# One stage of a two-layer transformer kernel: query products in row tiles, weighted values in column tiles, softmax divided ahead of the transposes, Silu by Tanh

### Which function is being tuned?

```python
# third block: layer 0 feed-forward, inputs of each product quantized in blocks of 32
gate = _mx_linear(x, w_gate); up = _mx_linear(x, w_up)
inter = jax.nn.silu(gate) * up
x = _layernorm(x + _mx_linear(inter, w_down))
# fourth block: layer 1 attention, 16 heads, q rank 192, latent 64, rope 64, v 128
q = (rmsnorm(x @ q_a_w, q_a_ln_w) @ q_b_w).reshape(B, T, 16, 192)
kv_raw = x @ kv_a_w
kv_latent = rmsnorm(kv_raw[..., :64], kv_a_ln_w)
k_rope = kv_raw[..., 64:].reshape(B, T, 16, 64)
kv = (kv_latent @ kv_b_w).reshape(B, T, 16, 256)
k = concatenate([kv[..., :128], k_rope], -1); v = kv[..., 128:]
probs = softmax(where(causal, q @ k^T / sqrt(192), min), -1)
x = _layernorm(x + (probs @ v).reshape(B, T, 2048) @ o_w)
```

### What does the change do?

Seven edits, six of them in the joined stage:

- Queries. A head's query product has 192 rows: 128 in one matmul and 64 in a second, the second padded with zero rows to 128. After, the 64 rows of two heads lie in the two halves of the partitions (`q_w`, `QT` and `QN` hold them twice), and the second matmuls come in pairs, on rows 0 to 63 and on rows 64 to 127, to two PSUM banks.
- Probabilities times latent. Before, four matmuls a group with the probabilities as weights and 65 columns moving; after, two with 64 columns of the latent as weights (each in its own half of the output partitions) and 256 columns of probabilities moving. The result is the heads' output already transposed, so the eight transposes of `turn_heads` are gone.
- Softmax. The sum now comes from Exp's accumulator; VectorE multiplies the 128x512 exponentials by the reciprocals before they are transposed, where it divided the 128x256 product after.
- Copies of the heads: four of 128x256, two on ScalarE and two on VectorE, where there were two of 128x512.
- Silu. ScalarE computes Tanh of half the gate, and VectorE (1 + tanh) * gate; the factor 1/2 is put into the scales of `w_up`.
- The order of the work on every engine is changed to suit, e.g. the first scores of the next batch come between the two halves of its queries.
- In the first stage the weights are placed in the new halves; the clearing of `q_w` is gone.

```diff
@@ TensorE
+            def queries(b, n):
                 pe.wait_ge(qn_copied, b + 1)
...
+                for odd in range(2):
+                    for j in range(4):
+                        pe.matmul(p_f[1 - odd][:, 128 * j:128 * j + 128], sh.q_w[:, 0, 8 * n + 4 * odd + j, :], QT[:, 0, :],
+                                  start=(j == 0), stop=False, skip_group_check=True)
                 for j in range(4):
-                    h = 4 * g + j
-                    pe.matmul(bank[:, 128 * j:128 * j + 128], sh.q_w[:, 0, h, :], QT[:, 0, :], start=True, stop=False)
-                    last = pe.matmul(bank[:, 128 * j:128 * j + 128], sh.q_w[:, 1, h, :], QT[:, 1, :],
-                                     start=False, stop=True)
+                    for odd in range(2):
+                        rows = slice(64 * odd, 64 * odd + 64)
+                        last = pe.matmul(p_f[1 - odd][:, 128 * j:128 * j + 128], sh.q_w[rows, 1, 8 * n + 4 * odd + j, :],
+                                         QT[rows, 1, :], start=False, stop=(j == 3), skip_group_check=True)
                 last.then_inc(q_ready, 1)
-            def turn_heads(b, n):
...
-                for k in range(4):
-                    last = pe.transpose(p_f[1 - n][:, 128 * k:128 * k + 128],
-                                        RN[:, 8 * n + 2 * k:8 * n + 2 * k + 2, :].rearrange("p h l -> p (h l)"),
-                                        sh.ident[:, :])
@@ turn_exps
-                pe.wait_ge(exp_done, n + 1)
+                pe.wait_ge(normed, n + 1)
@@ weigh
-                for j in range(4):
-                    last = pe.matmul(p_o[:, j, 0:LATENT + 1], PT[g % 2][:, j, :], LL[b % 2][:, LATENT:2 * LATENT + 1],
-                                     start=True, stop=True)
+                exps = PT[g % 2][:, :, :].rearrange("p (k o) s -> p k o s", o=2)
+                for odd in range(2):
+                    rows = slice(LATENT * odd, LATENT * (odd + 1))
+                    last = pe.matmul(p_o[rows, :, :], LL[b % 2][:, rows], exps[:, :, odd, :], start=True, stop=True)
@@ ups
-                    pe.wait_ge(silu_done, 2 * m + f + 1)
+                    pe.wait_ge(gated, 2 * m + f + 1)
@@ step of TensorE
                 if later:
                     queries(c + 1, 0)
                 if now:
                     weigh(c, 3)
-                if later:
-                    queries(c + 1, 1)
                 if inner:
                     down(c + 2)
                 if later:
-                    queries(c + 1, 2)
-                    queries(c + 1, 3)
                     scores(c + 1, 0)
-                if now:
-                    turn_heads(c, 0)
-                    turn_heads(c, 1)
-                if later:
+                    queries(c + 1, 1)
                     scores(c + 1, 1)
-                    turn_exps(c + 1, 0)
                 if now:
                     project(c)
+                if later:
+                    turn_exps(c + 1, 0)
@@ ScalarE
-                    act.activation(SG[f][:, :], p_m[f][:, :], ACT.Silu).then_inc(silu_done, 1)
+                    act.activation(SG[f][:, :], p_m[f][:, :], ACT.Tanh, scale=0.5).then_inc(tanh_done, 1)
...
+                act.activation(HT[:, 2 * g:2 * g + 2, :], p_o[:, :, :], ACT.Copy).then_inc(heads_act, 1)
...
                     last = act.activation(PQ[g % 2][:, j, :], p_s[g % 2][:, j, :], ACT.Exp,
-                                          bias=NM[b % 2][:, 4 * g + j:4 * g + j + 1])
+                                          bias=NM[b % 2][:, 4 * g + j:4 * g + j + 1],
+                                          accum_out=SM[g % 2][:, j:j + 1])
@@ VectorE
+                    dve.scalar_tensor_tensor(SG[f][:, :], SG[f][:, :], 1.0, p_m[f][:, :], ALU.add, ALU.mult).then_inc(gated, 1)
...
+                dve.tensor_copy(HT[:, 2 * g:2 * g + 2, :], p_o[:, :, :]).then_inc(heads_dve, 1)
...
-                dve.reciprocal(RD[:, :], p_o[:, :, LATENT]).then_inc(divide_steps, 1)
-                dve.wait_ge(divide_steps, 2 * n + 1)
-                dve.tensor_tensor(RN[:, 4 * g:4 * g + 4, :], p_o[:, :, 0:LATENT], broadcast_inner(RD[:, :], LATENT),
-                                  ALU.mult).then_inc(divide_steps, 1)
+                dve.reciprocal(RD[g % 2][:, :], SM[g % 2][:, :]).then_inc(inverted, 1)
+                dve.wait_ge(inverted, n + 1)
+                dve.tensor_tensor(PQ[g % 2][:, :, :], PQ[g % 2][:, :, :], broadcast_inner(RD[g % 2][:, :], 128),
+                                  ALU.mult).then_inc(normed, 1)
```

More of the change, by code:

```diff
@@ L610 @@
 PLACE_AT = (3, 4, 5, 6)
-IN_LOADS, OUT_LOADS = 6, 4
+IN_LOADS, OUT_LOADS = 8, 4
 LATENT, ROPE, NOPE, V_HEAD, Q_LORA = 64, 64, 128, 128, 192
@@ L694, in self_attention @@
         raw_loaded = [sem(f"raw_loaded{n}") for n in range(3)]
-        in_loaded, out_w_loaded, cleared = sem("in_loaded"), sem("out_w_loaded"), sem("cleared")
+        in_loaded, out_w_loaded = sem("in_loaded"), sem("out_w_loaded")
         out_loaded = sem("out_loaded")
@@ L883, in absorb @@
                         h = 8 * half + k
-                        last = pe.matmul(p_x[0:(128, 64)[c], 64 * k:64 * k + 64], AQN[:, h, 128 * c:min(128 * c + 128, Q_LORA)],
+                        at = slice(0, 128) if c == 0 else slice(64 * (k // 4), 64 * (k // 4) + 64)
+                        last = pe.matmul(p_x[at, 64 * k:64 * k + 64], AQN[:, h, 128 * c:min(128 * c + 128, Q_LORA)],
                                          AKT[:, h, :], start=True, stop=True)
@@ L1045, in quantize @@
                         wait(dve, mx_scaled, t)
-                    weight_step(dve, s, raw[n][:, HALF * k:HALF * (k + 1)], scratch).then_inc(quant_steps, 1)
+                    weight_step(dve, s, raw[n][:, HALF * k:HALF * (k + 1)], scratch,
+                                UP_SCALE if n == 1 else 1.0).then_inc(quant_steps, 1)
             def maxima(b, g):
@@ L1256, in load_weights @@
                     act.dma_start(ALN[:, 0:1], q_ln[0:128, :]).then_inc(in_loaded, 16)
-                    act.dma_start(ALN[0:64, 1:2], q_ln[128:192, :]).then_inc(in_loaded, 16)
+                    for copy in range(2):
+                        act.dma_start(ALN[64 * copy:64 * copy + 64, 1:2], q_ln[128:192, :]).then_inc(in_loaded, 16)
                     act.dma_start(AQR[:, 0], q_b_rope[0:128]).then_inc(in_loaded, 16)
-                    act.dma_start(AQR[0:64, 1], q_b_rope[128:192]).then_inc(in_loaded, 16)
+                    for copy in range(2):
+                        act.dma_start(AQR[64 * copy:64 * copy + 64, 1], q_b_rope[128:192]).then_inc(in_loaded, 16)
                 if b == 3:
@@ L1271, in load_weights @@
                                   mx_in[2].rearrange("(t p) i -> p t i", p=128)).then_inc(raw_loaded[2], 16)
-            rows = (slice(0, 128), slice(0, 64))
             def place_rope(b):
@@ L1279, in place_rope @@
                     act.wait_ge(in_loaded, 16 * IN_LOADS)
[L1280 to L1283, removed]
+                to = sh.q_w[:, c].rearrange("p (h o) c -> p h o c", o=2)[:, :, odd, 64 * odd:64 * odd + 64]
+                act.activation(to, AQR[:, c].rearrange("p (h o) c -> p h o c", o=2)[:, :, odd, :],
+                               ACT.Copy, scale=ALN[:, c:c + 1]).then_inc(rope_placed, 1)
             def place_absorbed(n, m):
@@ L1289, in place_absorbed @@
                     half, c = m // 2, m % 2
[L1290 to L1294, removed]
+                    parts_of = ((slice(0, 128), 0, 8),) if c == 0 else ((slice(0, 64), 0, 4), (slice(64, 128), 4, 4))
+                    for rows, first, heads in parts_of:
+                        to = sh.q_w[rows, c, 8 * half + first:8 * half + first + heads].rearrange("p (h o) c -> p h o c", o=2)
+                        source = p_x[rows, 64 * first:64 * (first + heads)].rearrange("p (h o l) -> p h o l", o=2, l=LATENT)
+                        for odd in range(2):
+                            last = act.activation(to[:, :, odd, 64 * (1 - odd):64 * (1 - odd) + 64], source[:, :, odd, :],
+                                                  ACT.Copy, scale=ALN[rows, c:c + 1])
                 else:
@@ L1386, with weight_step @@
 WEIGHT_BITS = 1
+UP_SCALE = 0.5
 WEIGHT_LARGEST = 6.0
-def weight_step(dve, s, x, w):
+def weight_step(dve, s, x, w, scale):
     to_grid = 1.5 * 2.0 ** (23 - WEIGHT_BITS)
@@ L1413, in weight_step @@
     if s == 9:
-        return dve.tensor_scalar(w["half"], w["top"], 0.5, None, ALU.mult)
+        return dve.tensor_scalar(w["half"], w["top"], 0.5 * scale, None, ALU.mult)
     return dve.tensor_scalar(w["rounded"], w["rounded"], WEIGHT_LARGEST / 2, -WEIGHT_LARGEST / 2, ALU.min, ALU.max)
@@ L1493, in mx_latent_attention @@
         QN = sb("la_qn", [S, 2 * 128], F32)
-        LL = [sb(f"la_ll{u}", [S, 2 * LATENT + 1], F32) for u in range(2)]
+        LL = [sb(f"la_ll{u}", [S, 2 * LATENT], F32) for u in range(2)]
         QT = sb("la_qt", [128, 2, S], F32)
@@ L1501, in mx_latent_attention @@
```

(129 more changed lines are left out.)

16 lines of the change are left out of this document (removed).

### What does the profiler show before the change?

How to read it: one execution, slowest core, us unless ns; L and a number is a source line. 1 busy time by engine, 2 the same in 40 slices (tenths; PEclk the granted TensorE clock), 3 DMA queues, 4 the chain that set the end, 5 groups by cost and what they waited for, 6 DMA issues and landing times. The chain is left out here.

```text
span 1250.8 us, 26560 instructions
## 1 busy us (share of the span) xinstructions
PE 1042.8 (83%) x9056; PEld 820.1 (66%) x9056; DVE 865.1 (69%) x2003; ACT 620.5 (50%) x1316; POOL 503.1 (40%) x959
## 2 busy tenths in 40 slices
PE   4768899838788459999999999999994888849997
PEld 3546666515555238999999999999982555526665
DVE  3468999437888457777777777777544788838886
ACT  2335556317888425444444444444331887835554
POOL 5357778733343223333333333333332343313332
PEclk8989999868999779999999999999996999979999
DMA  7789999444564340000010000000014354421111
GB/s 133 168 186 206 230 186 163 98 118 106 135 150 126 74 93 10 26 26 28 29 30 27 26 26 27 22 23 18 19 32 116 102 147 129 115 65 35 50 50 42
DMA packets 131383, 106.14 MB, mean 85 GB/s; under 512 B 16080, under 2 KB 123904, under 8 KB 131264
## 3 DMA queue, kind: packets, MB, share of 16 engines
q1 hardware_dynamic: 117952, 93.72, 32.0%
q10 hardware_dynamic: 11344, 8.72, 2.6%
q0 software_dynamic: 1968, 2.16, 1.1%
HBM read 64.71 MB, written 29.43 MB: 75 GB/s over the span
## 5 line engine op out<-in xcount | busy, mean ns | idle before, releaser
L389 DVE TENSOR_REDUCE ca_nm<-ca_p_s 128x2 f32<-128x512 f32 x256 | 168.4, 685 | 44.2 <-PE ca_p_s L298 42.1
L529 ACT ACTIVATE ca_pt<-ca_p_e 128x512 f32<-128x512 f32 x256 | 139.3, 594 | 9.9 <-PE ca_p_e L318 4.1
L318 PE MATMUL ca_p_e<-ca_qs,ca_ks 128*128 128x256 bf16 x512 | 99.8, 277 | 52.4 <-ACT ca_pt L529 50.5
L298 PE MATMUL ca_p_s<-ca_ks,ca_qs 96*128 96x256 bf16 x512 | 103.1, 286 | 31.3 <-DMA ca_ks<-k_stack 30.9
L1895 ACT ACTIVATE la_pq<-la_p_s,la_nm 128x128 f32<-128x128 f32 x256 | 73.2, 368 | 79.8 <-DVE la_nm L1980 79.7
L1708 PE MATMUL la_p_f<-la_qt,q_w 128*128 128x128 f32 x512 | 101.4, 280 | 4.2 <-ACT la_lt L1876 3.4
L521 ACT ACTIVATE ca_qs<-ca_p_m 32x1024 bf16<-32x1024 bf16 x64 | 65.1, 1017 | 72.6 <-PE ca_p_m L308 71.8
L1709 PE MATMUL la_p_f<-la_qt,q_w 128*128 128x128 f32 x512 | 99.0, 275 | 0.0
L61 POOL TENSOR_TENSOR la_kk<-la_lt,one 64x1024 f32<-64x1024 f32 x32 | 61.0, 1907 | 77.3 <-ACT la_lt L1876 76.1
L318 PEld LDWEIGHTS ca_p_e<-ca_qs,ca_ks 128*128 128x128 bf16 x512 | 40.3, 98 | 76.2 <-ACT ca_qs L521 64.4
L1708 PEld LDWEIGHTS la_p_f<-la_qt,q_w 128*128 128x128 f32 x512 | 77.6, 192 | 7.1 <-ACT la_lt L1876 7.0
(11 more groups left out here) (268 smaller groups left out, 2818.0 us busy)
## 6 DMA issues: line engine op xcount, KB each, us to landing
sa_qks<-sa_qkp SPq DMA_DIRECT2D x96, 128.0 KB, 5.0
ca_qs<-q_stack SPq DMA_DIRECT2D x32, 384.0 KB, 4.5
ca_ks<-k_stack SPq DMA_DIRECT2D x32, 384.0 KB, 5.5
ca_ct<-in_ctx_t SPq DMA_DIRECT2D x32, 128.0 KB, 5.2
ca_xr<-x_state SPq DMA_DIRECT2D x32, 128.0 KB, 2.1
x_state<-ca_xn SPq DMA_DIRECT2D x32, 128.0 KB, 2.0
k_stack<-sa_cxp SPq DMA_DIRECT2D x16, 192.0 KB, 2.5
q_stack<-sa_parts SPq DMA_DIRECT2D x16, 192.0 KB, 2.5
```

The lines of the kernel that those rows point to most:

```text
L298: last = pe.matmul(p_s[n % 3][:, qc, :], QS[b % 3][0:STACK, h, 128 * qc:128 * qc + 128], KS[b % 3][0:STACK, h, :], start=True, stop=True)
L318: last = pe.matmul(p_e[h % 2][:, kc, :], KS[(2 * i + u) % 3][:, h, 128 * kc:128 * kc + 128], QS[(2 * i + u) % 3][:, h, :], start=True, sto ...
L389: dve.tensor_reduce(NM[u][:, h, :], p_s[(H * (2 * i + u) + h) % 3][:, :, :], AX.X, ALU.max, negate=True).then_inc(max_done, 1)
L529: act.activation(PT[h // 4][:, h % 4, :, :], p_e[h % 2][:, :, :], ACT.Exp, scale=SCALE).then_inc(exp_done, 1)
```

### How fast was the old version?

| | |
|---|---|
| median of 3 runs | 1253.08 us (1252.28 to 1257.88) |
| the profiled execution | 1252.79 us, span 1250.8 us |
| busy over the span | PE 83%, PEld 66%, DVE 69%, ACT 50%, POOL 40% |
| PE busy, 40 slices, in tenths | `4768899838788459999999999999994888849997` |
| DVE busy, 40 slices, in tenths | `3468999437888457777777777777544788838886` |
| table loads of ScalarE in the joined stage (one for Silu, one for Exp, in each step) | 1283 ns each |

### What was expected?

The prediction took TensorE to bound the joined stage: 4.4 us cut per step, less 1.5 us of stalls, leaves about 2.8 us, 45 us over 16 steps. It forecast 1208 us, 8 times in 10 between 1180 and 1236.

### Faster or slower?

The edit saved 3.4% of the run time.

The changed kernel takes 1214.44 us (median of 4 runs, 1210.73 to 1215.05) beside 1255.48 us for the kernel before in runs on the same chips: a ratio of 0.9663, 95% interval 0.9621 to 0.9706. That is 41 us less. The profiled execution has a span of 1213.0 us.

A forecast was written before the change was run, and what follows sets the result against it.

The forecast's parts named there:

- TensorE bounds the stage, and a cut of its work cuts the step until VectorE is in its way: Joined stage: TensorE busy 49.81 of 50 us, step near 30 us; cuts shorten it until VectorE, about 21 us, limits.
- 24 was forecast: VectorE in the joined stage: Silu 1.4 us, wider products 1.0 and smaller pieces 0.4 bring it to about 24 us a step.
- 1.5 us of the 4.4 go back as stalls: Joined stage: with VectorE nearly full and division and gate ahead of TensorE's work, 1.5 us of the saving is lost.
- The terms of the 4.4 us: TensorE's savings per step: row tiles 1.8 us, head transposes 0.9, latent product 1.7, leaving a step of about 25.5 us.
- Row tiles, forecast -1.8 us: Queries, 7.2 us a step: half is 64-row parts, and two row tiles at once save half of that half, 1.8 us.
- Column tiles, forecast -1.7 us: Latent product: about 0.9 us a group falls to 0.45 us with two 256-column matmuls in column tiles, saving 1.7 us a step.
- 0.45 that was estimated: Latent product per group, judged from 1024 column-tile instructions of 256 columns busy for 68.5 us, 0.07 us each.
- Transposes of the heads, forecast -0.9 us: TensorE, joined stage: the eight transposes of the heads go, saving 0.9 us a step.
- 2.8 was forecast after stalls: Joined stage: net gain of about 2.8 us a step, the 4.4 us saved less 1.5 us of stalls.
- The ends of the program were put at nothing: Whole program: the forecast took 45 us from 16 steps of the joined stage and gave no term for time outside them.
- 45 us were forecast in all: Whole kernel: about 2.8 us a step gained over 16 steps, 45 us, for a time of 1208 us.
- Tanh for Silu: ScalarE loses its table changes and gains accumulator reads, off the path; VectorE gains two 128x512 operations, 1.4 us a step.

### Why was the prediction right, and which of its terms were not?

**The main cause.** The joined stage is TensorE's own work, before and after, and the change shortens that work: the steady step went from 30.12 to 26.64 us, and between 630 and 830 us of the changed kernel no wait of TensorE for another engine shows. The cleanest single price is that of the row tiles: with full query products put back and nothing else changed in the stage, the kernel took 1230.16 us, so 16 of the 41 us came back, and the step took 1.28 us more, with no new wait of TensorE. With the latent product put back on the whole array it took 1231.58 us, 17 us, but 0.77 of its 1.34 us a step are two waits for copies that this edit itself splits in two; about 0.6 us are the product. With both put back it took 1243.61 us, 29 us more than the changed kernel (the same two waits included). The 12 us that are left to the kernel before belong to what that run keeps of the change, above all the missing transposes of the heads, which took 0.88 us a step. The new order and the division ahead of the transposes were not tried alone.

**"TensorE bounds the stage, and a cut of its work cuts the step until VectorE is in its way": right, and VectorE was less in the way than forecast.** It rose from 21.8 to 24.8 us a step (24 was forecast) and is busy 93% of the step. Yet with 1.34 us a step of idle work put on it, to 96% busy, the kernel took 1214.12 us, and with the two Silu operations taken off it again 1213.78 us: the steady step was 26.63 us in both. A high busy share did not make it the limit.

**"1.5 us of the 4.4 go back as stalls": this step failed.** No wait of TensorE for VectorE shows in the change, and all of TensorE's work outside the changed parts takes 17.66 us a step, where it took 17.62. The order helped instead: the last group's transposes of exponentials now stand in front of the next batch's queries and cover the wait for ScalarE's copies of the queries' inputs, 0.41 us a step.

**The terms of the 4.4 us were too large, by about as much as the stalls.**

- Row tiles, forecast -1.8 us: the traces show -1.10, and undoing them costs 1.28. The tiles do overlap: sixteen 64-row weight loads, for eight products, take 0.97 us, half the time of full ones. What was missed is the ends of each run. Eight products in tiles take 1.09 us from start to start rather than the 0.90 of a perfect half, and the eight full ones ahead of them 1.98 rather than 1.79, and there are two such runs a step.
- Column tiles, forecast -1.7 us: -1.13. A group takes 0.58 us, not the 0.45 that was estimated beside a row of products in tiles of 32 columns. Even the 1.13 is too much: ahead of three of the four groups other work takes 0.2 us longer, which the sum of the groups leaves out. With that, the gain is nearer 0.6 us a step, as much as the run with the product put back leaves beside its two waits.
- Transposes of the heads, forecast -0.9 us: -0.88.

The sum of these is -3.1 us, where -4.4 was forecast, and with the 0.41 us the step is 3.48 us shorter, where 2.8 was forecast after stalls. That the terms, too large by 1.3 us, and the stalls of 1.5 us that did not come nearly cancelled is luck.

**The ends of the program were put at nothing.** The forecast was the step's gain times 16, and 16 times 3.48 us would be 56 us. The total is 41 us less: in the profiled executions the fifteen intervals between the residuals that close the batches gained 46.9 us, the last of them being longer than before (17.07 us for 15.37), and 9.1 us were lost ahead of the first residual and behind the last. That this offset a step's gain larger than forecast (3.48 us for 2.8) is luck too: 45 us were forecast in all.

The Trainium skill, in "TensorEngine Tiling (Array Packing)", section "Key Properties", says that changing the tiling mode drains TensorE. The trace fits that in the query runs, where the full products ahead of the tiled ones take 0.19 us longer than without tiles (1.98 for 1.79), and the tiled ones 0.19 us longer than half of full ones (1.09 for 0.90). No run here shows that a drain is the cause, and the page gives no price.

**Tanh for Silu is worth nothing here.** With Silu put back the kernel took 1213.78 us, the same. Tanh takes two table loads of 1.28 us a step off ScalarE, which was busy less than half of the time and off the path. The Trainium skill, in "ScalarE: Activation LUTs", section "Table sets: the hidden batching unit", puts tanh in the set of exp; the trace agrees, with no table load in the changed stage and two a step when Silu is put back.

**Row tiles pay only with the rest.** Put alone into the kernel before (with the first scores moved between the halves of the queries), they made it 7 us slower, 1262.58 us: a pair fills both banks at once, and the second half of the queries and the head transposes each wait 0.8 us a step for the copies that empty them. In the full change the head transposes, which used the same banks, are gone, and VectorE starts its copy 1.1 us behind ScalarE's (747.76 and 746.71 us), where it started 3.0 us behind in that run (752.62 and 749.64). Another order of the copies was not tried.

**What is not settled.** The fifteen intervals of the stage are 46.9 us shorter, but the total is 41 us less. In the profiled executions the first batch's residual came 5.1 us later (518.2 us in the changed kernel, 513.1 before) and the time behind the last was 4.0 us longer (308.9 against 304.9 us). The first varies: it came at 514.8 to 519.2 us in the six other runs, without a clear pattern by what they changed, and the mean granted clock up to 460 us was 0.88 in the changed kernel and 0.91 in the one before. The second does not: the time behind the last residual was 308.4 to 308.9 us in the changed kernel and the five runs built on it, and 304.9 and 305.7 us in the kernel before and the run built on that. So the longer end comes with something that all forms of the changed kernel share, and not with the tiles or with Tanh; what it is was not tried.

### What carries over to other kernels?

Decide what bounds a stage by adding work to the engine in doubt: 1.34 us more on a 93% busy VectorE cost nothing, while the 1.1 us of query products put back on TensorE came back in full. Look at the waits of such a run too: an edit that puts one thing back can bring waits of its own, as the split copies did for 0.77 of 1.34 us. Size array tiles by the start-to-start time of a whole run with its two ends, not by the overlap of the tiles, and keep the runs long. In this kernel a pair of tiles that filled two banks at once needed both emptied before the next user, 0.8 us twice a step: look at who frees the banks before splitting a product over them.

### What did the runs show of the hardware?

VectorE's busy time here seems to hold stretches that are not work, and they move. The normalisation of 128x256 elements took 0.40 us at its shortest and 1.47 us (median) before; after, 1.80. A stretch of the changed kernel's timeline shows what stands beside it:

```profile
733.71 1.91 POOL L1446 TENSOR_TENSOR mx_qi<-mx_g_rounded,mx_g_half 128x1024 bf16<-128x1024 bf16 x1
...
733.97 1.80 DVE L2044 TENSOR_SCALAR la_xn<-la_y,la_mv,la_rstd 128x256 f32<-128x256 f32 x1
```

It ends at 735.77 us, 0.15 us after GpSimd's product ends at 735.62. A 128x40 operation that takes 0.18 us likewise took 1.85 us (745.56 to 747.41) beside GpSimd's copies of the latent. That the two engines end together points to VectorE held up behind GpSimd; no run took GpSimd's work away to prove it. Read so, some 3 us of VectorE's 24.8 us a step are such time (1.40 and 1.67 us more than the shortest of the same form), and the share of busy time overstates how full it is. The run with 1.34 us of work added bears that out: the busy time rose by only 0.8 us a step, and the normalisation's median fell from 1.80 to 1.59 us.
